# Attention with queries and keys turned once and placed by DMAs, and an exponential for each bank of scores

### What does this kernel compute?

```python
qkv = layernorm(x) @ w_qkv                    # 256 -> 3 * 256
q, k, v = heads(split(qkv))                   # 16 heads of 16 columns
q = q * cos + rotate_half(q) * sin            # and k in the same way
attn = softmax(einsum('bhid,bhjd->bhij', q, k) * 16 ** -0.5)
x = x + layernorm(einsum('bhij,bhjd->bhid', attn, v) @ w_out + b_out)
x = x + layernorm(moe(layernorm(x)) + shared(layernorm(x)))
```

### What was edited?

Four things change. (1) The rotated q and k keep their columns in order; TensorE turns 128 columns of q and 128 of k, for two groups at a time, in two jobs of four transposes, ScalarE copies the high part from `misc` and VectorE subtracts it to get the low part. (2) Per group, 24 DMAs of 16 partitions by 512 elements, all issued by SyncE, place the parts in the rows of `q_st` and `k_st`. (3) The maxima of a whole group are turned in one job of 16 rows, copied by ScalarE to `max_rows`, and placed by 4 DMAs. The staging by GpSimd and the six turning jobs of a group go; rows of zeros and ones are written to the eight `q_st` and `k_st` by GpSimd at the start. (4) Each exponential covers one bank, and the two score matmuls of a round each wait for the exponential of their own bank alone; the natural scores stand between them. The order of the work starts one group earlier, and the natural scores run 14 rounds ahead in place of 12.

```diff
...
     rope_b = sb("rope_b", [P, 2 * D])
-    qk = [sb(f"qk{i}", [P, 2 * NG, QT, GH * HD]) for i in range(2)]
+    qk = [sb(f"qk{i}", [P, QT, 2 * D]) for i in range(2)]
     v_aug = [sb(f"v_aug{i}", [P, QT, H, 2 * HD]) for i in range(2)]
-    stage_q = [sb(f"stage_q{i}", [P, QT, GH * 64], F32R) for i in range(3)]
-    stage_k = [sb(f"stage_k{i}", [P, QT, GH * 64], F32R) for i in range(2)]
-    q_st = [[sb(f"q_st{i}{p}", [P, N], F32R) for p in range(2)] for i in range(3)]
-    k_st = [[sb(f"k_st{i}{p}", [P, N], F32R) for p in range(2)] for i in range(3)]
+    turned_hi = [sb(f"turned_hi{k}", [P, N], F32R) for k in "qk"]
+    turned_lo = [sb(f"turned_lo{k}", [P, N], F32R) for k in "qk"]
+    q_st = [sb(f"q_st{i}", [P, 2, N], F32R) for i in range(4)]
+    k_st = [sb(f"k_st{i}", [P, 2, N], F32R) for i in range(4)]
     probs = [[sb(f"probs{k}{p}", [P, 2, N]) for p in range(2)] for k in range(2)]
-    negmax = [sb(f"negmax{p}", [P, QT, 2]) for p in range(2)]
+    negmax = [sb(f"negmax{i}", [P, 2, QT, 2]) for i in range(2)]
+    parts = sb("parts", [P, QT, 2, 2, 2])
+    part_r = sb("part_r", [P, QT, 2, 2], F32R)
+    max_rows = sb("max_rows", [2 * GH, N], F32R)
     o_t = sb("o_t", [P, N])
...
         sem(x) for x in "qk_ps qk_out v_ps v_done rope_part rope_part_v rope_sum qk_done".split())
-    stage_hi, staged, tr_ps, q_done, k_done, nat_ps, max_done, nm_hi, nm_done = (
-        sem(x) for x in "stage_hi staged tr_ps q_done k_done nat_ps max_done nm_hi nm_done".split())
+    turn_ps, high_done, low_done, nat_ps, max_done, nm_hi, nm_done = (
+        sem(x) for x in "turn_ps high_done low_done nat_ps max_done nm_hi nm_done".split())
     mt_ps, mt_done, sc_ps, exp_done, av_ps, ot_done, nt_ps, rden_done, on_done = (
         sem(x) for x in "mt_ps mt_done sc_ps exp_done av_ps ot_done nt_ps rden_done on_done".split())
+    placed = [[sem(f"placed{i}{p}") for p in range(2)] for i in range(2)]
+    max_placed = [sem(f"max_placed{i}") for i in range(2)]
...
     NGT = B * NG
-    LEAD = 12
-    ROUNDS = [(G, r) for G in range(-2, NGT) for r in range(8)]
+    LEAD = 14
+    ROUNDS = [(G, r) for G in range(-3, NGT) for r in range(8)]
     TAIL = (NGT, 0)
...
     A_JOBS = [("xt", 0), ("xt", 1), ("qk", 0), ("qk", 1), ("qk", 2), ("v", 0), ("qk", 3), ("v", 1)]
-    A_LEAD = 6
+    A_LEAD = 7
     A_TURN = [("xt", 0), ("xt", 1), ("qk", 0), ("qk", 1), ("qk", 2), ("qk", 3), ("v", 0), ("v", 1)]
...
+    def turn_at(G):
+
+        J = (G + 3) // 2
+        return J if G % 2 and J < NGT // 2 else None
+
...
-        if r in (0, 1, 4, 5):
-            job = ("q", "k")[r % 2], G + 2, r // 4
-        elif r in (2, 6):
-            job = "m", G + 1, r // 4
-        else:
-            what, n = A_TURN[(G + A_LEAD) % NG * 2 + r // 4]
+        if r == 3:
+            return ("m", G + 1, 0) if 0 <= G + 1 < NGT else None
+        if turn_at(G) is not None and r in (1, 2):
+            return "turn", turn_at(G), r - 1
+        if r in ((5, 7) if G % 2 else (1, 5)):
+            what, n = A_TURN[(G + A_LEAD) % NG * 2 + (r == (7 if G % 2 else 5))]
             job = what, (G + A_LEAD) // NG, n
             return job if 1 <= job[1] < B else None
-        return job if 0 <= job[1] < NGT else None
+        return None
...
-    def by_group(x):
-        return x.rearrange("p (g c) -> p g c", c=GH * HD)
+    PLACED = 16 * 12
+
+    def wait_placed(engine, G, p):
+
+        engine.wait_ge(placed[G % 2][p], PLACED * (G // 2 + 1))
...
+
+        def place(G, p):
+            J, half = G // 2, G % 2
+            for kind, (st, rows) in enumerate(((q_st[G % 4], ((0, 0), (16, 1), (32, 0))), (k_st[G % 4], ((0, 0), (16, 0), (32, 1))))):
+                if p == 0:
+                    sp.wait_ge(low_done, J * 2 + kind + 1)
+                if kind == 0 and p == 0 and G >= 4:
+                    sp.wait_ge(sc_ps, (G - 4) * 16 + 16)
+                for a in range(2):
+                    src = slice(HD * (half * GH + 2 * p + a), HD * (half * GH + 2 * p + a) + HD)
+                    for off, part in rows:
+                        sp.dma_start(st[64 * a + off:64 * a + off + HD, p, :].bitcast(F32),
+                                     (turned_hi, turned_lo)[part][kind][src, :].bitcast(F32)).then_inc(placed[G % 2][p], 16)
+
+        def place_maxima(G):
+            sp.wait_ge(mt_done, G + 1)
+            for p in range(2):
+                for a in range(2):
+                    i = 2 * p + a
+                    sp.dma_start(q_st[G % 4][64 * a + 48:64 * a + 50, p, :].bitcast(F32),
+                                 max_rows[2 * i:2 * i + 2, :].bitcast(F32)).then_inc(max_placed[G % 2], 16)
+
+        sp.wait_ge(consts, 1)
+        for G in range(-3, NGT):
+            if 0 <= G + 2 < NGT:
+                place(G + 2, 1)
+            if 0 <= G + 1 < NGT:
+                place_maxima(G + 1)
+            if G + 3 < NGT:
+                place(G + 3, 0)
         sp.wait_ge(filled, 64)
...
         nc.gpsimd.memset(zero[:, :], 0.0).then_inc(zero_done, 1)
-        for i in range(3):
-            nc.gpsimd.memset(stage_q[i][:, :, :].bitcast(F32), 0.0)
-        for i in range(2):
-            nc.gpsimd.memset(stage_k[i][:, :, :].bitcast(F32), 0.0)
         for i in range(2):
...
         last.then_inc(ones_v, 1)
-        pool.wait_ge(ones_v, 1)
-        for i in range(2):
-            ones = stage_k[i][:, :, :].bitcast(F32).rearrange("p t (a r) -> p (t a) r", r=64)
-            last = nc.gpsimd.memset(ones[:, :, 48:50], 1.0)
+        for st in q_st + k_st:
+            last = nc.gpsimd.memset(st[:, :, :].bitcast(F32), 0.0)
+        last.then_inc(zero_done, 1)
+        pool.wait_ge(zero_done, 2)
+        for st in k_st:
+            for a in range(2):
+                last = nc.gpsimd.memset(st[64 * a + 32:64 * a + 64, :, :].bitcast(F32), 1.0)
         last.then_inc(consts, 1)
...
                 pool.wait_ge(qk_done, n)
+            if b > 1 and t == 0:
+                pool.wait_ge(turn_ps, (b - 1) * QT)
             rope_products(nc.gpsimd, t, rope_a, rope_b, rope_part)
             pool.wait_ge(rope_part, (n - elsewhere) * 3 + 3)
-            nc.gpsimd.tensor_tensor(qk[b % 2][:, :, t, :], by_group(rope_a[:, :]), by_group(rope_b[:, :]),
-                                    ALU.add).then_inc(qk_done, 1)
-
-        def stage(G):
-            b, g = G // NG, G % NG
-            if g == 0:
-                pool.wait_ge(qk_done, b * QT + QT)
-            if G >= 3:
-                pool.wait_ge(mt_ps, (G - 3) * 2 + 2)
-            if G >= 2:
-                pool.wait_ge(tr_ps, (G - 2) * 4 + 4)
-            q_src, k_src = (qk[b % 2][:, g + kind * NG, :, :].rearrange("p t (i j) -> p (t i) j", j=HD) for kind in range(2))
-            q_cols, k_cols = (buf[:, :, :].rearrange("p t (i c) -> p (t i) c", c=64) for buf in (stage_q[G % 3], stage_k[G % 2]))
-            for off in (0, 32):
-                last = nc.gpsimd.tensor_copy(q_cols[:, :, off:off + HD], q_src)
-            for off in (0, 16):
-                last = nc.gpsimd.tensor_copy(k_cols[:, :, off:off + HD], k_src)
-            last.then_inc(stage_hi, 1)
-            pool.wait_ge(stage_hi, G + 1)
-            nc.gpsimd.tensor_tensor(q_cols[:, :, 16:32], q_src, q_cols[:, :, 0:16].bitcast(F32), ALU.subtract).then_inc(staged, 1)
-            nc.gpsimd.tensor_tensor(k_cols[:, :, 32:48], k_src, k_cols[:, :, 0:16].bitcast(F32), ALU.subtract).then_inc(staged, 1)
+            nc.gpsimd.tensor_tensor(qk[b % 2][:, t, :], rope_a[:, :], rope_b[:, :], ALU.add).then_inc(qk_done, 1)
...
         row_scale(1)
-        stage(0)
-        for G in range(-2, NGT):
+        for G in range(-3, NGT):
             b, turn = (G + A_LEAD) // NG, (G + A_LEAD) % NG
-            if turn in (2, 3) and 1 <= b < B:
-                rope(b, 2 * turn - 3)
-            if 0 < G + 3 < NGT:
-                stage(G + 3)
             if norm_at(G) is not None:
...
             if turn in (1, 2) and 1 <= b < B:
-                rope(b, 2 * turn - 2)
+                for t in (2 * turn - 2, 2 * turn - 1):
+                    rope(b, t)
...
         def misc_job(what, Gm, p):
-            if what == "q":
-                act.wait_ge(tr_ps, Gm * 4 + 2 * p + 1)
-                nc.scalar.copy(q_st[Gm % 3][p][:, :], misc[:, :]).then_inc(q_done, 1)
-            elif what == "k":
-                act.wait_ge(tr_ps, Gm * 4 + 2 * p + 2)
-                nc.scalar.copy(k_st[Gm % 3][p][:, :], misc[:, :]).then_inc(k_done, 1)
+            if what == "turn":
+                act.wait_ge(turn_ps, Gm * 2 + p + 1)
+                if Gm > 0 and p == 0:
+                    for G in (2 * Gm - 2, 2 * Gm - 1):
+                        for pair in range(2):
+                            wait_placed(act, G, pair)
+                nc.scalar.copy(turned_hi[p][:, :], misc[:, :]).then_inc(high_done, 1)
             elif what == "m":
-                act.wait_ge(mt_ps, Gm * 2 + p + 1)
-                nc.scalar.copy(q_st[Gm % 3][p][:, :], misc[:, :]).then_inc(mt_done, 1)
```

(107 more changed lines are left out.)

### What did one profiled run look like?

How to read it: one execution, slowest core, us unless ns; L and a number is a source line. 1 busy time by engine, 2 the same in 40 slices (tenths; PEclk the granted TensorE clock), 3 DMA queues, 4 the chain that set the end, 5 groups by cost and what they waited for, 6 DMA issues and landing times. The chain is left out here.

```text
span 1120.2 us, 17632 instructions
## 1 busy us (share of the span) xinstructions
PE 908.8 (81%) x5490; PEld 599.3 (54%) x5491; DVE 701.6 (63%) x1434; ACT 645.5 (58%) x1143; POOL 437.1 (39%) x532
## 2 busy tenths in 40 slices
PE   4599999999999999999884677645991899969871
PEld 3355454554544555444431676524881788758761
DVE  4657777676777767766660588845330566636775
ACT  2247777777777777777765576531440677654442
POOL 6454262533525245252100344403675011126883
PEclk9569999999999999999999777756996899989896
DMA  9600000000000000000001121001222555422443
GB/s 329 228 1 1 1 1 1 1 1 1 1 1 1 1 2 1 1 1 1 1 1 46 37 68 52 26 3 43 89 94 76 165 164 176 162 97 76 127 122 114
DMA packets 43365, 64.80 MB, mean 58 GB/s; under 512 B 5026, under 2 KB 34210, under 8 KB 43298
## 3 DMA queue, kind: packets, MB, share of 16 engines
q1 hardware_dynamic: 34274, 36.67, 10.4%
q0 software_dynamic: 9024, 27.27, 7.4%
HBM read 30.37 MB, written 33.55 MB: 57 GB/s over the span
## 5 line engine op out<-in xcount | busy, mean ns | idle before, releaser
L328 DVE TENSOR_REDUCE negmax<-ring 128x2 f32<-128x1024 f32 x256 | 313.1, 1224 | 151.5 <-PE ring L475 150.5
L290 ACT ACTIVATE probs<-score 128x1024 f32<-128x1024 f32 x256 | 264.7, 1034 | 17.5 <-PE score L487 13.1
L487 PE MATMUL score<-q_st,k_st 64*128 64x512 f32 x512 | 129.5, 500 | 30.2 <-ACT probs L290 29.9
L499 PE MATMUL av<-probs,v_aug 128*32 128x512 f32 x1024 | 137.2, 608 | 1.2 <-ACT probs L290 1.1
L455 PEld LDWEIGHTS misc<-identity_r,stage_q 128*128 128x128 f32 x512 | 69.6, 197 | 116.6 <-issue 77.4
L475 PE MATMUL ring<-k_st,q_st 48*128 48x512 f32 x512 | 108.5, 414 | 0.0
L455 PE MATMUL misc<-identity_r,stage_q 128*128 128x128 f32 x512 | 87.8, 295 | 11.4 <-POOL stage_q L218 9.4
L141 POOL TENSOR_TENSOR rope_a<-qk_raw,cos 128x512 f32<-128x512 f32 x30 | 38.5, 1282 | 149.1 <-ACT qk_raw L249 147.5
L1162 POOL DMA_INDIRECT rows_in<-O,slots_i x64 | 63.9, 999 | 60.0 <-DVE slots_i L1148 32.9
L487 PEld LDWEIGHTS score<-q_st,k_st 64*128 64x128 f32 x512 | 48.4, 184 | 71.9 <-ACT probs L290 38.2
L1255 DVE TENSOR_TENSOR m_xlo<-m_bx,m_xhi 128x256 fp32r<-128x256 f32 x80 | 34.0, 425 | 72.8 <-ACT m_xhi L1236 72.8
(11 more groups left out here) (212 smaller groups left out, 2157.4 us busy)
## 6 DMA issues: line engine op xcount, KB each, us to landing
rows_in<-zero SPq DMA_DIRECT2D x4, 2560.0 KB, 18.9
m_rows<-rows_in SPq DMA_DIRECT2D x40, 256.0 KB, 2.7
rows_out<-m_y POOLq DMA_DIRECT2D x20, 512.0 KB, 3.4
X<-in_x SPq DMA_DIRECT2D x8, 512.0 KB, 7.1
out<-X SPq DMA_DIRECT2D x8, 512.0 KB, 3.2
p_raw<-in_experts_t SPq DMA_DIRECT2D x8, 384.0 KB, 3.2
p_raw<-in_experts_t SPq DMA_DIRECT2D x8, 320.0 KB, 3.0
rows_in<-O,slots_i POOLq DMA_INDIRECT x64, 2.4
```

The lines of the kernel that those rows point to most:

```text
L290: nc.scalar.activation(probs[r // 2 % 2][r % 2][:, :, :], score[:, :, :], ACT.Exp, scale=HD ** -0.5).then_inc(exp_done, 1)
L328: nc.vector.tensor_reduce(negmax[p][:, t, :], ring[RING_AT["nat", (Gn, p, t)] % 2][:, :, :], AX.X, ALU.max, negate=True).then_inc(max_done, 1)
L487: last = nc.tensor.matmul(score[:, a, :], k_st[G % 3][p][rows, kt * P:(kt + 1) * P], q_st[G % 3][p][rows, :], start=True, stop=True)
L499: last = nc.tensor.matmul(av[32 * i:32 * i + 32, :], v_aug[b % 2][:, kt, g * GH + i, :], probs[kt % 2][i // 2][:, i % 2, :], start=kt == 0 ...
```

### What were the times without the change?

| | before |
|---|---|
| median of 3 runs | 1120.04 us (1118.4 to 1121.02) |
| the profiled execution, its own time | 1121.94 us |
| its span in the trace | 1120.2 us |
| busy: TensorE (PE), VectorE (DVE), ScalarE (ACT), GpSimd (POOL) | 908.8, 701.6, 645.5, 437.1 us |
| first exponential of the attention | at 68.06 us |

### What did the forecast say?

TensorE's program order was taken to bound the attention, at 16.9 us a group. Sum: 1120 - 80 (turning matmuls) + 30 (lost score overlap) + 15 (start) + 7 (stalls on SyncE's issues) = 1092 us, range 1050 to 1132 us.

### What happened to the run time?

The edit cost 14.5% of the run time.

The changed kernel takes 1281.65 us (median of 8 runs, 1280.02 to 1285.03), beside 1119.69 us for the kernel before in the same comparison: a ratio of 1.1452, with a 95% interval of 1.1433 to 1.147. It is slower by 162 us.

The account below looks back on a forecast made before the run.

Parts of the forecast that it names:

- 7 us of waiting: ScalarE's stall for SyncE's serial issues and a landing: 0.4 us sixteen times, 7 us added to the forecast.
- the turnings taken off TensorE are worth 80 us: TensorE's attention order: of 24 turning matmuls a group 8 are left, saving 2.65 us a group, some 80 us over about 30.
- dividing the scores costs 30 us: Natural scores between a round's two score matmuls lose overlap: 0.12 us a round, 1 us a group, 30 us in all.
- 50 were forecast: Net gain in the attention: 80 us saved on turning matmuls less 30 us for lost overlap of the score matmuls.
- the start costs 15 us: GpSimd's memsets at the start take about 22 us where staging took 5, delaying the first exponential by 15 us.
- The count of memsets: At the start GpSimd must write 24 memsets of 1024 elements, about 22 us at 0.9 us each.
- an issue takes 0.37 us: SyncE's queue: 28 issues at 0.37 us, from a range of 0.33 to 0.53, and 2 us of landing make 12.4 us.
- the loop stalls for 0.4 us sixteen times: In every second group, 12.4 us of issues and landing against some 12 us available stalls 0.4 us, 7 us in all.
- the strongest way to the other side: At 0.53 us an issue SyncE's chain takes 16.8 us, ScalarE stalls 4.8 us sixteen times, about 1160 us; slower had chance 0.15.
- the stall is what does not fit into six rounds: From a group's copied maxima to ScalarE's overwrite, 28 issues and a landing must fit six rounds, some 12 us.
- The clock: The profile before, between 84 and 308 us, was read at full clock; the forecast has no term for a slower one.

### Why was the prediction wrong?

The change made the kernel slower, 1281.65 us against 1119.69 us (ratio 1.1452, 1.1433 to 1.147), where 1092 us and a gain were forecast.

The main cause is the queue of SyncE. Each group needs 24 small DMAs to place queries and keys and 4 to place maxima, and SyncE starts one every 0.64 us: 36.0 us of issues for two groups. The turned tiles have one set of buffers, so the next turning waits until the last of these has landed, and 7.6 us of landing and serial work go by before SyncE has something to issue again. This loop of 43.63 us for two groups replaced the 33.9 us that TensorE's order needed before. With 12 of the 28 issues handed to GpSimd, and the same bytes moved, the kernel took 1138.13 us; with the 24 placing DMAs left out from the fifth group on, 1105.44 us in one run. So placing costs 1281.65 - 1105.44 = 176 us, where the forecast had put 7 us of waiting in its sum, and 143.5 us of it go with a second issuing engine.

Point by point:

- *That the turnings taken off TensorE are worth 80 us, and dividing the scores costs 30 us.* The net size was nearly right, but by luck, as two errors cancelled. Without placing, the attention runs from its first exponential to its last in 496.6 us against 536.9 us before, 40 us less where 50 were forecast. But the divided scores and exponentials, put alone into the kernel before, cost nothing: that stretch fell from 536.9 to 530.2 us, and the time from 1122.58 to 1110.4 us (ratio 0.9892, 0.9835 to 0.9949). Apart, the four matmuls of a round held TensorE for 0.78 us in the mean of six rounds, where two pairs had held it for 0.70 in five, but the waits for the exponentials went in return (13.2 to 0.1 us in 364 us). If the parts add up, which no run shows, the turnings and the rest of the change gave some 34 us and not 80.
- *That the start costs 15 us.* The first exponential came at 89.94 us after 68.06 us, so 22 us. The count of memsets was wrong (16 of 1024 elements, not 24; the constants were ready at 19.7 us after some 9.4 us), and the rest is SyncE again: its 48 issues of the first two groups run from 46.67 to 76.99 us, ScalarE stands still for 13.84 us until the last has landed, and the first maxima follow that turning, at 84.00 us.
- *That an issue takes 0.37 us, so that the loop stalls for 0.4 us sixteen times.* This is the step that failed. The rows at hand, of loads into the chip, were 0.33 and 0.53 us, and a value near the lower end was taken without a stated reason. The placing DMAs took 0.59 us, 0.633 us from start to start, and those of the maxima nearly as long, whether they move 32 KB or 4 KB. So a small size did not make an issue cheap. Nor was a full queue holding them back, for the first one on an idle queue (at 46.67 us) took 0.62 us. In the forecast's own sum 28 issues and a landing are then 19.7 us against 12 us, a stall of 7.7 us sixteen times, or 123 us, and the time about 1208 us. The chain was named as the strongest way to the other side, at 0.53 us an issue and 1160 us, with a chance of 0.15 for slower; even that bound on the issue was too low.
- *That the stall is what does not fit into six rounds.* The forecast set the 28 issues of one group against six rounds. This too was too kind. ScalarE waited 163.7 us in 15 times for the landing. The issues of a whole loop count, 56 and not 28: the first 28 alone ran for 18.38 us (304.34 to 322.72 us), longer than a group, so the second 28 began late. The queue has work for 36.0 of 43.63 us and stands empty for the rest, waiting for maxima that the same stall delayed. With two sets of turned tiles that rest shrank to gaps of at most 1.13 us (between 249 and 340 us), and the kernel still took 1182.11 us (ratio 1.0537, 1.0471 to 1.0603): 28 issues at a mean of 0.675 us are 18.9 us a group, more than the 16.9 us that the group took before.
- *The clock.* The forecast left it at full speed. While the loop waits, TensorE does little, and the granted clock falls to half. Windows view of the kernel after, as the wait begins (TensorE busy for 0.45 of 5 us), in the wait, right after it and later (busy us of TensorE, its weight loads, VectorE, ScalarE and GpSimd, then the clock and the share of the DMA engines):

```profile
286.00:291.00 5.00, 0.45 (x2) 0.45 (x3) 0.19 (x1) 0.35 (x1) 0.00 (x0) 0.70 0.23 52
291.00:298.50 7.50, 2.63 (x11) 0.25 (x9) 0.00 (x0) 0.33 (x1) 0.00 (x0) 0.50 0.21 48
298.50:304.80 6.30, 5.26 (x22) 2.96 (x22) 4.78 (x12) 3.77 (x8) 0.00 (x0) 0.50 0.00 1
304.80:309.00 4.20, 4.20 (x30) 1.54 (x28) 3.36 (x4) 3.31 (x7) 0.00 (x0) 0.97 0.08 19
```

The 0.50 is the level of 1.2 GHz, and it lasts through the serial work that ends the loop, where four transposes take 1.11 us (at 299.54 us) and not 0.66 us (at 306.56 us, four of the same size). So the wait makes its own tail longer. What the clock alone cost was not separated; it was back at 1.00 without the placing.

The Trainium skill, "DMA: Bandwidth & Descriptors", section "Issuing engines are not separate DMA queues", says that starting DMAs from several engines saves only the sequencer's time to start them, which is usually small beside the DMA. This case agrees with the first half and is an exception to the second: between 84 and 308 us the DMA engines were busy for 0.16 of the time, and the time to start was 36.0 of 43.63 us of the loop, so a second issuing engine gave 143.5 us. The same page's section "Anatomy of one DMA — SWDGE (gpsimd) path" puts the fixed cost of a DMA at about 2 us, for GpSimd's path; the median here, from SyncE's queue, is 1.9 to 2.0 us from issue to landing.

Open: what makes up the remaining gap between 1138.13 us, with GpSimd issuing 12 of the 28, and 1105.44 us, without placing. In the attention itself, from the first exponential to the last, it is 42 us (538.9 against 496.6 us), partly hidden by an earlier start. The natural scores' waits for keys, 14.5 us between 200 and 500 us, are part of it, and they end with the landing of the 12 that SyncE kept and issues behind the maxima; the rest was not separated.

### What carries over to other kernels?

Before many small DMAs replace work on an engine, count the issues of one period on their queue, multiply by the time of an issue of the same kind from a trace, and set it against the period: here 28 issues at 0.633 us are 17.7 us against a group of 16.9 us, so the queue alone is slower than what it replaces. The kernel before had no DMA of this kind, and at the 0.53 us of its loads 28 issues would have been 14.8 us and looked safe; so measure a few of the new DMAs first. Then follow the buffer that the DMAs read from back to its next writer; with one set, landing and the work behind it add to the issues instead of hiding under them. And read the smallest rows for their idle time: nine copies of 5.3 us in all carried 97 us of waiting.

### What was unexpected of the hardware?

- An issue on SyncE of a DMA from one on-chip tile to another took 0.59 us (0.633 us from start to start) for 16 rows of 2 KB; four of two rows each took 2.44 us together, as long a piece. Loads of tables at the start of the same kernel took 0.43 to 0.52 us. On GpSimd an issue of the same placing took about 0.49 us.
- Now and then one issue took 0.5 to 1.3 us longer than the others: 20 to 87 us apart in the changed kernel and 20 to 46 us apart with two sets of turned tiles (for example 2.31 us for two where 1.22 is usual). No run shows why.
